# Attention tiles kept in PSUM up to their halves, norm on TensorE from every key chunk, and the first layer's experts laid between the heads' pieces

**Profile.** How to read it: one execution, slowest core, us unless ns; L and a number is a source line. 1 busy time by engine, 2 the same in 40 slices (tenths; PEclk the granted TensorE clock), 3 DMA queues, 4 the chain that set the end, 5 groups by cost and what they waited for, 6 DMA issues and landing times.

```text
span 432.6 us, 5295 instructions; the slowest of 8 cores (418.5 to 432.6 us)
## 1 busy us (share of the span) xinstructions
PE 389.0 (90%) x1667; PEld 316.3 (73%) x1667; DVE 330.5 (76%) x492; ACT 232.2 (54%) x426; POOL 268.2 (62%) x241
## 2 busy tenths in 40 slices
PE   4999696988898889898998998998989999999994
PEld 4888484766787768777876776766768778888883
DVE  5477989999889988999874685775875896844534
ACT  3357374756574657563643454554656844444432
POOL 3528778798769876997464575765811345565451
PEclk9599786898688868887888899999999999999998
DMA  6502505030302020111556667567330236655401
GB/s 147 148 11 93 85 2 81 3 86 1 85 2 73 0 74 1 48 58 51 91 137 159 144 171 173 146 170 182 141 104 0 74 83 203 197 165 144 150 0 48
DMA packets 17500, 40.39 MB, mean 93 GB/s; under 512 B 2528, under 2 KB 3264, under 8 KB 17472
## 3 DMA queue, kind: packets, MB, share of 16 engines
q1 hardware_dynamic: 17472, 40.05, 35.5%
HBM read 39.40 MB, written 0.64 MB: 93 GB/s over the span
## 4 chain that ended last, share of the span: by engine, by line
PE 36%; DVE 35%; issue 14%; ACT 7%; POOL 5%; DMA 2%; SPq 0%; DVEq 0%; ACTq 0%; POOLq 0%
PE ring_ps L90 7%; PE ring_ps L91 7%; PE ring_ps L92 7%; DVE a_lo L1195 5%; PE acc_ps L90 4%; POOL scratch L1453 4%; DVE a_lo L1237 4%; PE acc_ps L92 4%; PE acc_ps L91 4%; DVE scratch L1251 3%; DVE a_hi L1193 3%; DVE y_lo L1222 3%; DVE scratch L1211 2%; ACT a_hi L839 2%; DVE scratch L1206 2%
## 5 line engine op out<-in xcount | busy, mean ns | idle before, releaser
L1453 POOL TENSOR_TENSOR scratch<-scratch 128x512 f32<-128x512 f32 x48 | 66.2, 1378 | 68.4 <-DMA scratch<-gates 34.2
L1412 POOL TENSOR_TENSOR w_lo<-w_raw,w_hi 128x512 fp32r<-128x512 f32 (+1 forms) x42 | 69.5, 1657 | 38.7 <-ACT w_hi L727 38.7
L90 PE MATMUL ring_ps<-xn_hi,w_hi 128*128 128x512 f32 (+1 forms) x208 | 85.4, 411 | 5.9 <-POOL w_lo L1412 5.1
L91 PE MATMUL ring_ps<-xn_lo,w_hi 128*128 128x512 f32 (+1 forms) x208 | 84.2, 405 | 0.0
L92 PE MATMUL ring_ps<-xn_hi,w_lo 128*128 128x512 f32 (+1 forms) x208 | 84.2, 405 | 0.0
L839 ACT ACTIVATE a_hi<-scratch 128x512 fp32r<-128x512 f32 x54 | 34.2, 632 | 84.0 <-DVE scratch L1251 78.6
L1237 DVE TENSOR_TENSOR a_lo<-scratch,a_hi 128x512 fp32r<-128x512 f32 x54 | 60.8, 1127 | 18.5 <-ACT a_hi L839 17.5
L1428 POOL TENSOR_TENSOR scratch<-scratch 128x384 f32<-128x384 f32 (+1 forms) x48 | 61.1, 1291 | 19.0 <-ACT scratch L801 18.5
L1251 DVE TENSOR_TENSOR scratch<-scratch,ring_ps 128x512 f32<-128x512 f32 x48 | 32.6, 680 | 43.9 <-POOL scratch L1453 43.9
L90 PEld LDWEIGHTS ring_ps<-xn_hi,w_hi 128*128 128x128 f32 x208 | 42.1, 203 | 17.3 <-DVE scratch L1251 6.7
L1439 POOL TENSOR_TENSOR scratch<-scratch 128x384 f32<-128x384 f32 (+2 forms) x48 | 45.8, 955 | 9.3 <-DVE sum_lo L1199 6.0
(11 more groups left out here) (226 smaller groups left out, 803.0 us busy)
## 6 DMA issues: line engine op xcount, KB each, us to landing
scratch<-gates SPq DMA_DIRECT2D x24, 512.0 KB, 5.6
w_raw<-in_w_e SPq DMA_DIRECT2D x34, 256.0 KB, 3.6
w_raw<-in_w_e SPq DMA_DIRECT2D x20, 384.0 KB, 3.4
w_raw<-in_w_qk SPq DMA_DIRECT2D x8, 384.0 KB, 3.5
wc_raw<-in_w_c SPq DMA_DIRECT2D x8, 256.0 KB, 2.7
scratch<-g_rows SPq DMA_DIRECT2D x7, 256.0 KB, 5.6
w_raw<-in_w_v SPq DMA_DIRECT2D x4, 256.0 KB, 4.2
w_raw<-in_w_mix SPq DMA_DIRECT2D x3, 256.0 KB, 3.1
```

The lines of the kernel that those rows point to most:

```text
L90: pe.matmul(out, w_hi, x_hi, start=first, stop=False)
L91: pe.matmul(out, w_hi, x_lo, start=False, stop=False)
L1412: pool.tensor_tensor(w_lo[:, p % W_SLOTS, 0:width], w_raw[:, p % RAW_SLOTS, 0:width], w_hi[:, p % W_SLOTS, 0:width].bitcast(F32), ALU.subt ...
L1453: pool.tensor_tensor(act_io, act_io, ex.e_gate[:, r % 4], ALU.mult).then_inc(ex.gated, 1)
```

**Timings so far.**

- time, median of 3 runs: 435.47 us (434.34 to 435.69)
- profiled execution, span of the slowest core: 432.6 us (cores from 418.5)
- granted TensorE clock of that core: 0.880 (others 0.934 to 0.951, core 0 0.880)
- busy: PE, DVE, ACT, POOL: 389.0, 330.5, 232.2, 268.2 us
- first layer's heads (first norm product to the last): 45.1 to 204.5 us
- first layer's experts (first output product to the last): 214.6 to 319.6 us
- POOL waiting for a DMA of gates, before the gate product: 34.2 us, 12 times
- ACT waiting for a norm product of PE: 44.6 us, 16 times

**Task.**

```python
x = hidden_states                                   # (8, 512, 256)
xn = layernorm(x)
s = L0_attention(xn); g = silu(L0_ffn(xn)); x = x + s * g
xn = layernorm(x)
s = L1_mixer(xn);     g = silu(L1_ffn(xn)); x = x + s * g

# L0_attention: 8 key/value heads, 2 query heads for each, head size 128
a = (q @ k.T / sqrt(128)) ** 2
a = where(causal, a * exp(G_t - G_s), 0)            # G: running sum of log gates
y = (a @ v) / (sum(a) + 1e-6)                       # per query
out = y @ Wc + bc
# L0_ffn: 32 routed experts (6 of 32 by groups), 2 shared; hidden size 128
acc += gate[e] * (relu(xn @ w1[e].T) ** 2) @ w2[e].T
```

**Modification.**

- The score tiles are cut anew: six tiles for one key/value head instead of two times three. VectorE multiplies a tile by the decay in PSUM (the decay is now the square root, and applied before the square), ScalarE squares it twice, once into the high half in SBUF and once in place in PSUM, and VectorE takes the low half from PSUM. The decay product, the sum of key chunks and their splits leave GpSimd.
- The norm is made on TensorE from all 1280 columns of each query head, high and low.
- `y` stays in PSUM too, and the output product of a head is made for each head instead of for two heads together, with its own additions.
- The router's work is moved to head 0, its gates are turned in head 1 and are replaced by their square roots; an expert then is relu(z) times the root on VectorE, and two squares on ScalarE. There is one bank for z.
- Of the 34 experts, 2 are laid into head 1, 3 into head 2, 5 into each of heads 3 to 7, and 4 follow after the heads. The low halves of their weights are all made on GpSimd.

```diff
-FIRST0, FIRST1 = SHARED0 - 1, SHARED1 - 1
 N0, N1 = E0 + SHARED0, E1 + SHARED1
...
+SLOTS = 5
+def fills(h):
+    if h == 1:
+        return [0, None, None, 1, None]
+    if h == 2:
+        return [None, None, 2, 3, 4]
+    return [5 + (h - 3) * SLOTS + s for s in range(SLOTS)] if 3 <= h < HKV else [None] * SLOTS
+LAST_IN = fills(HKV - 1)[-1]
+TAIL = range(LAST_IN + 1, N0)
...
+def in_order(h):
+    there = [[("e0", e, W_E0)] if e is not None else [] for e in fills(h)]
+    ahead = [("qk", h + 1, W_QK)] if h + 1 < HKV else []
+    return there[:3] + [ahead] + there[3:]
+STEPS = [step for h in range(HKV) for step in in_order(h)] + [[("e0", e, W_E0)] for e in TAIL]
...
 W_MAX = max(cols for _, _, cols in PIECES)
 RAW_SLOTS, W_SLOTS = 3, 6
-WC_SLOTS = 3
-Y_SLOTS = 3 * REP
+WC_SLOTS = 2
+Y_SLOTS = 2 * REP
+H_SLOTS = 3
 MIX_G, MIX_V, MIX_U = range(3)
 CONSTS = 7
...
+CHUNKS = [(0, 512), (512, 384), (896, 256), (1152, 128)]
 CAUSAL = 1280
+SCORES = [((0, 0),), ((1, 0),), ((2, 0), (2, 1)), ((3, 0), (3, 1)), ((0, 1),), ((1, 1),)]
+NSCORE = len(SCORES)
+SCORE_AT = [0]
+for of in SCORES:
+    SCORE_AT.append(SCORE_AT[-1] + sum(CHUNKS[j][1] for j, _ in of))
+A_AT = {(j, q): SCORE_AT[n] + m * CHUNKS[j][1] for n, of in enumerate(SCORES) for m, (j, q) in enumerate(of)}
+TURNS = (0, REP, 1)
...
+        def proj_bank(h, turn):
+            return z_ps if h == 0 and turn == 1 else proj_ps
+        def score_bank(h, n):
+            return score_ps[:, (h * NSCORE + n) % 2, 0:SCORE_AT[n + 1] - SCORE_AT[n]]
...
+            def project(h, turn):
+                n = TURNS[turn]
+                if turn == 0:
                     wait_w(pe, "qk", h)
                     pe.wait_ge(xn_ready, HALVES)
+                if h == 0:
+                    after(pe, qk_ready, turn - 1)
+                elif turn:
...
...
+            def scores(h, n):
+                if n == 0:
+                    pe.wait_ge(qk_ready, 3 * h + 2)
+                    if h == 0:
+                        pe.wait_ge(v_ready, TT)
+                if n == 2:
+                    pe.wait_ge(qk_ready, 3 * h + 3)
+                after(pe, a_ready, h * NSCORE + n - 1)
+                j, q = SCORES[n][0]
+                both = len(SCORES[n]) == REP
+                keys, queries = slice(j * P, (j + 1) * P), slice(j * P, T)
+                heads = slice(0, REP) if both else q
+                to = score_bank(h, n)
+                if both:
+                    to = to.rearrange("p (q t) -> p q t", q=REP)
+                mm = product3(pe, to, qk_hi[:, REP, keys], qk_lo[:, REP, keys],
+                              qk_hi[:, heads, queries], qk_lo[:, heads, queries], True, True)
+                mm.then_inc(scored, 1)
+            def norm(h, q):
                 i = h * REP + q
                 if i == 0:
+                    pe.wait_ge(decay_raw, 1)
+                after(pe, fixed, 3 * (i - 1) + 2)
+                pe.wait_ge(a_ready, h * NSCORE + (NSCORE if q else 4))
+                for j, (_, width) in enumerate(CHUNKS):
+                    at = A_AT[j, q]
+                    pe.matmul(norm_ps[:, T - width:T], ones_r[:, :], a_hi[:, at:at + width], start=(j == 0), stop=False)
+                    mm = pe.matmul(norm_ps[:, T - width:T], ones_r[:, :], a_lo[:, at:at + width], start=False, stop=(j == TT - 1))
+                mm.then_inc(summed, 1)
+            def weigh(h, q):
+                i = h * REP + q
+                if i == 0:
+                    pe.wait_ge(g_t_ready, 1)
+                if q == 0 and h == HKV // 2:
                     pe.wait_ge(v_ready, 2 * TT)
...
+            def output(h, chunk):
+                pe.wait_ge(wc_ready, h + 1)
+                if chunk:
+                    pe.wait_ge(out_added, KC * h + 1)
+                elif h == HKV - 1:
+                    pe.wait_ge(out_added, KC * h)
+                for q in range(REP):
                     i = h * REP + q
                     pe.wait_ge(y_ready, i + 1)
                     at = q * D + chunk * P
+                    mm = product3(pe, proj_ps, wc_hi[:, h % WC_SLOTS, at:at + P], wc_lo[:, h % WC_SLOTS, at:at + P],
+                                  y_hi[:, i % Y_SLOTS], y_lo[:, i % Y_SLOTS], q == 0, q == REP - 1)
+                mm.then_inc(out_ready, 1)
...
+            def z_first(e):
+                after(pe, ex0.gated, e)
+                wait_w(pe, "e0", e)
+                for k in range(KC):
+                    mm = product3(pe, z_ps, w(w_hi, "e0", e, k * P), w(w_lo, "e0", e, k * P),
+                                  xn_hi[:, k], xn_lo[:, k], k == 0, k == KC - 1)
+                mm.then_inc(ex0.z_ready, 1)
+            def out_first(e):
+                if e == 0:
+                    pe.wait_ge(v_ready, 2 * TT)
+                pe.wait_ge(ex0.h_split, e + 1)
+                for chunk in range(KC):
+                    at = KC * P + chunk * P
+                    mm = product3(pe, acc_ps[:, chunk], w(w_hi, "e0", e, at), w(w_lo, "e0", e, at),
+                                  h_hi[:, e % H_SLOTS], h_lo[:, e % H_SLOTS], e == 0, e == N0 - 1)
+                    if e == N0 - 1:
+                        mm.then_inc(ex0.acc_ready, 1)
+                if e < N0 - 1:
+                    mm.then_inc(ex0.used, 1)
+            def fill(e):
+                if e is not None:
+                    z_first(e)
+                    if e:
+                        out_first(e - 1)
...
+                f, last = fills(h), h == HKV - 1
+                scores(h, 0)
+                scores(h, 1)
+                if h == 0:
+                    values(1, [0])
+                fill(f[0])
+                scores(h, 2)
+                scores(h, 3)
+                if h == 0:
+                    values(1, [1])
+                fill(f[1])
+                scores(h, 4)
+                norm(h, 0)
+                weigh(h, 0)
+                scores(h, 5)
+                if h:
+                    output(h - 1, 0)
+                else:
+                    values(1, [2])
+                fill(f[2])
+                if h:
+                    output(h - 1, 1)
+                if h == 1:
+                    pe.wait_ge(out_added, KC)
+                    turn_gates(0, weight0, proj_ps)
                 if not last:
+                    project(h + 1, 0)
                 if h == 0:
                     values(1, [3])
+                fill(f[3])
+                if not last:
                     project(h + 1, 1)
                     project(h + 1, 2)
...
                 weigh(h, 1)
+                fill(f[4])
+            for e in TAIL[:-1]:
+                fill(e)
+            output(HKV - 1, 0)
+            fill(TAIL[-1])
+            output(HKV - 1, 1)
+            out_first(N0 - 1)
...
             def decays(h):
-                row = g_row if h else out_ps
+                row = g_row if h else norm_ps
                 if h:
                     act.wait_ge(g_loaded, 16 * h)
                 else:
                     act.wait_ge(g_spread, 1)
-                after(act, decayed, (h - 1) * REP * NTILE)
-                for j, at, width in CHUNKS:
-                    ins = act.activation(decay[:, h % 2, at:at + width], row[:, T - width:T], ACT.Exp,
+                after(act, decayed, (h - 1) * NSCORE)
+                for j, (at, width) in enumerate(CHUNKS):
+                    ins = act.activation(decay[:, h % 2, at:at + width], row[:, T - width:T], ACT.Exp, scale=0.5,
                                          bias=neg_g[:, h * TT + j:h * TT + j + 1])
                 ins.then_inc(decay_raw, 1)
...
+            def qk_high(h, turn):
+                act.wait_ge(qk_proj, 3 * h + turn + 1)
+                act.activation(qk_hi[:, TURNS[turn]], proj_bank(h, turn), ACT.Copy).then_inc(qk_hi_ready, 1)
+            def square(h, n):
+                bank = score_bank(h, n)
+                act.wait_ge(decayed, h * NSCORE + n + 1)
+                act.activation(a_hi[:, SCORE_AT[n]:SCORE_AT[n + 1]], bank, ACT.Square, scale=DH ** -0.5)
+                act.activation(bank, bank, ACT.Square, scale=DH ** -0.5).then_inc(squared, 1)
...
+            def square_first(e):
+                if e is not None:
+                    act.wait_ge(ex0.gated, e + 1)
+                    after(act, ex0.used, e - H_SLOTS + 1)
+                    act.activation(h_hi[:, e % H_SLOTS], e_t[:, e % 2], ACT.Square)
+                    after(act, ex0.h_split, e - 1)
+                    act.activation(e_sq[:, e % 2], e_t[:, e % 2], ACT.Square).then_inc(ex0.h_ready, 1)
...
+                f, last, step = fills(h), h == HKV - 1, h * (SLOTS + 1)
+                if h:
+                    y_high(h - 1, 1)
...
+                square_first(f[0])
+                square(h, 2)
+                square(h, 3)
+                split_ahead(step + 1)
+                if h == 0:
+                    v_high(1, [1])
+                square_first(f[1])
+                square(h, 4)
+                log_norm(h, 0)
```

(176 more changed lines are left out.)

529 lines of the change are left out of this document (187 added, 342 removed).

**Predicted.** No engine was taken as full; the chain through one score bank pair, one projection bank and one z bank decides. Start 37, heads 3 x 31.5, 4 x 35, 27, tail 17: 315.5 against 319.6 us; 431 forecast, 412 to 451.

**Outcome.** The edit cost 4.0% of the run time.

The changed kernel takes 452.27 us (451.69 to 452.61) against 434.9 us: 1.040 times the time before, 95% interval 1.037 to 1.043. It is slower. The profiled execution has a span of 450.3 us, where the one before had 432.6.

What follows compares the result with a forecast made beforehand.

Steps and rivals of the forecast that it cites:

- The prices of the engines' steps: Time of single steps on 512 columns: VectorE reading PSUM 681 ns, ScalarE 594 ns.
- VectorE's work: VectorE's need in a head: about 16 us without experts, 1.6 for each expert, 24 with five.
- The full head: Heads 3 to 6, five experts in each: 35 us each, against 36.7 before.
- The start of the heads: The point in the kernel where the heads begin: at about 37 us.
- the last head with the end: Head 7 at 27 us and the tail after it at 17 us.
- Heads 0 to 2: The first three heads, with the routing in them: 31.5 us each.
- a bare head of 27 us laid out by hand: A head without experts, found by following its queues: 27 us, against 21.2 before.
- The way named for the other side: Single-bank waits keep TensorE's clock at 0.79 during experts' products: two microseconds more per head, about 448 us; slower had chance 0.39.

**Why the prediction was wrong.**

**Main cause.** The change was forecast to save 4 us and cost 17. The time is lost in the first heads, where the router has given no gates yet and few experts can be laid in. In the new order a head's work passes through single banks (one for projections and outputs, one for z, one for y), and through a pair of score banks that come free only after the decay, two squares and the low half. Where five experts fill these waits, TensorE keeps its full clock and the head is hardly longer than one without. Where few or none do, TensorE stands 2 to 5 us at a time, its granted clock falls to the level of 1.2 GHz, and what follows on the chain takes nearly twice as long. With all experts taken out of the heads a head took 37.6 us at a granted clock of 0.68 and 33.4 us on a core at 0.85, against 34.8 us with five experts in it at 1.00, and against 21.2 us for a head without experts before the change. From the first norm of head 0 to that of head 2, with two experts in between, the changed kernel needs 76.7 us, the old one 44.7 and 6.2 for the two experts: 25.8 us lost, and 5.7 more ahead of it. The full heads and the shorter end give 13.8 us back on this core, whose clock was 0.90 in the experts before; on a core that had 1.00 there they give back 2.8, and it lost 29.3 us in all (418.5 to 447.8).

**Steps that held.** The prices of the engines' steps: 695 ns for the decay product in PSUM and 685 for the low half, where 681 had been taken. VectorE's work: 15.5 us for a bare head and 23.0 for one with five experts, where 16 and 24 were forecast. The full head: 35 us forecast, 34.8 measured, the four of them 139.1 where 140 were forecast. The start of the heads, 35.3 us where 37 was forecast, and the last head with the end, 44.6 us where 44 was.

**The step that failed.** Heads 0 to 2 stood in the sum with 31.5 us each, 94.5 in all, from a bare head of 27 us laid out by hand, with nothing in it for a slow clock. They took 42.2, 40.4 and 35.8 us, 118.4 in all; these 23.9 us are more than the 21.9 by which the end of this part was missed. At full clock the layout of a bare head was not far off: with six unread matmuls in every empty slot it took 31.4 us, and about 28.6 without the two groups that lay on its chain (an estimate). What it left out is the clock: a bare head took 6 us less at full clock although it did more, 9 by the estimate. The profile before had shown heads at 0.77 and 0.78, and the new order puts more stands of TensorE into a head without experts, not fewer. Before, that clock was harmless: heads at 0.90 on another core took as long, since VectorE was busy nearly throughout. In the new order TensorE's products lie on the chain. The other part is head 0, the largest single miss (10.7 us): with the router and four tiles of values in it, it took some 6 us more than a bare head at the same clock, and kept most of its length when the clock was held up.

**The way named for the other side.** The slower case was put as the low clock spreading to the heads that hold experts, two microseconds for each head, giving 448 us. The size was near the measured 452, the place was not: the full heads ran at 1.00, and the loss lay in the heads with few experts or none.

**How much is clock, how much is waits.** Twelve unread matmuls in each empty slot of heads 0 to 2, work that nobody reads, made the kernel 8 us faster (444.5 us) and these heads 110.1 us long in place of 118.4. That much is shown to be clock. It is a lower bound, as the added work itself takes room on the chain. On cores that ran the kernel with bare heads at different clocks, the same head took 37.6 us at 0.68, 36.1 at 0.76 and 33.4 at 0.85, with no work added. Beside the clock stands the longer chain, about 28.6 against 21.2 us for a bare head at best. Its parts (the projection bank, the score pair, the norm's way through logarithm, exponential and two corrections) were not tried singly, and which of them weighs most is open.

**Two rivals.** The router's small steps don't explain the long heads in general: with all experts behind the heads, heads 2 to 6 had no step of it and took 33 to 39 us each. They do have a share in the first two. Head 1, with the roots, took some 1 us more than those behind it at the same clock. Head 0 took some 6 us more, and 8 or more with the clock held up; this holds the router and the values together, which no run parted, so its cause within head 0 stays open. The norm from every key chunk has a share: with its low halves left out, 20480 columns, the kernel took 446.8 us, 5.5 less by the medians, about 4 by the ratios to the kernel before. The change itself added 24576 columns, a real cost of that order. In the profiles heads 0 to 2 became 4.3 us shorter in all (mean of the cores), and each full head 0.7. But 446.8 us is still slower than before, and a bare head has the same norm as a full one, so it doesn't explain why a head with fewer experts is longer.

Of the clock, the Trainium skill, TensorE: Matmul & The Clock Gate, section "HAM oscillation — how this bites in real kernels", tells of a kernel whose short bursts of matmuls are each followed by a wait for a DMA, so that every burst starts at the slow clock, and advises a loop order in which TensorE does not wait between them. The traces here agree for waits on PSUM banks: 0.68 and 37.6 us for bare heads, 1.00 and 34.8 us for full ones.

**What to carry to other kernels.**

Filler work must reach the places that are idle. When a chain over several engines is made longer because other work will cover it, count the rounds in which that work does not exist yet, and price them by the uncovered chain with TensorE's part at half clock. Look at the granted clock by rounds, not by the kernel; unread matmuls in the empty slots (here 8 us less) show how much of the time hangs on it, and so do cores that run the same round at different clocks. But a low clock alone says little: where another engine is busy throughout, as in the heads before, it costs nothing. Filling one more round (head 2) made the kernel 7.5 us faster, 5.7 of it because two experts less were left behind the heads.

**What was not expected of the hardware.**

- More work made the kernel much faster: unread matmuls in the forty empty slots took the kernel with bare heads from 547.0 to 510.3 us, and a head with five experts (34.8 us) is shorter than one with none at a clock of 0.68 (37.6; 33.4 at 0.85).
- VectorE works on 512 columns in place in PSUM in 695 ns, about what it takes from PSUM to SBUF (685 ns); the low half of h, from SBUF, took 920 ns.
- 512 columns with new weights for each product take 0.227 us from start to start at full clock and 0.427 at half (medians in the kernel after). The Trainium skill, TensorE: Matmul & The Clock Gate, section "Wait — 56ns, not 53.3ns?", gives 215.7 and 426.7 ns; the traces agree at half clock and are some 5% above at full.
